# First attention: denominators from ones beside V, two chunks of heads per output tile

### What does this kernel compute?

```python
x = x + _L0_attn_ref(_layernorm(x, axis=-1), L0_attn_W_qkv, L0_attn_W_out)
x = x + _L0_ffn_ref(_layernorm(x, axis=-1), ...)

# _L0_attn_ref
qkv = jnp.einsum('bti,oi->bto', x, W_qkv)
...
q = _apply_rope(q, cos_sin)
k = _apply_rope(k, cos_sin)
scores = jnp.einsum('bhqd,bhkd->bhqk', q, k) / np.sqrt(HEAD_DIM).astype(np.float32)
causal = jnp.tril(jnp.ones((Tlen, Tlen), dtype=bool))
scores = jnp.where(causal[None, None], scores, -jnp.inf)
attn = jax.nn.softmax(scores, axis=-1)
o = jnp.einsum('bhqk,bhkd->bhqd', attn, v)
o = o.transpose(0, 2, 1, 3).reshape(Bsz, Tlen, D_MODEL)
return jnp.einsum('bti,oi->bto', o, W_out)
```

### What does the change do?

The tile of ones goes. V's tile, 32 columns per head, holds two chunks in turns: columns 0 to 15 take the 8 values of V at the place of the chunk's parity b and zeros at the other, and columns 16 to 31 the same with ones for values. So one product gives numerator and denominator, and two chunks are summed into one output tile. A shuffle on VectorE brings the denominators to the numerators' rows; logarithm, exponential, normalization and output projection are then done twice per sequence in place of four times (the projection: two products per half in place of four). V's copy out of PSUM becomes two copies. In every engine's list the steps are placed anew, and the second normalization's statistics move one period later, which adds a period at the end.

```diff
-        w_out = sb("w_out", [128, CHUNKS, 128])
+        w_out = sb("w_out", [128, 2, 128])
-        ones = sb("ones", [128, 32])
+        den = sb("den", [128, T])
-        oT = sb("oT", [128, CHUNKS, T])
+        oT = sb("oT", [128, 2, T])
+        def v_half(i, b):
+
+            return v[i][:].rearrange("p t (e b j) w -> p (t e) b j w", e=2, b=2)[:, :, b]
+
-            for p in range(SEQS - 2, SEQS + 2):
+            for p in range(SEQS - 2, SEQS + 3):
                 period(p, p % 2)
...
-            nc.gpsimd.memset(v[0][:], 0.0).then_inc(const_set, 1)
-            nc.gpsimd.memset(v[1][:], 0.0).then_inc(const_set, 1)
-            nc.gpsimd.memset(ones[:], 1.0).then_inc(const_set, 1)
+            for i in range(2):
+                nc.gpsimd.memset(v[i][:, :, :, 0:16], 0.0).then_inc(const_set, 1)
+                for b in range(2):
+                    for cols, value in ((slice(16, 24), 1.0 - b), (slice(24, 32), float(b))):
+                        nc.gpsimd.memset(v_half(i, b)[:, :, :, cols], value).then_inc(const_set, 1)
...
-                if c > 0 or live(s - 1):
-                    pe.wait_ge(oT_set, count(s, 4, c - 1))
-                for half in range(2):
-                    for kt in range(2):
-                        for j in range(4):
-                            h = 4 * c + j
-                            lhs = v[par][:, kt, h, :] if half == 0 else ones[:]
-                            dst = bank_o[32 * j:32 * j + 32, half * T + kt * 128:half * T + 256]
-                            src = probs[:, h % 8, 0:256] if kt == 0 else probs[:, h % 8, 256:384]
-                            last = nc.tensor.matmul(dst, lhs, src, start=(kt == 0), stop=(kt == 1), skip_group_check=True)
+                if c == 2 or c == 0 and live(s - 1):
+                    pe.wait_ge(oT_set, count(s, 2, c // 2 - 1))
+                for kt in range(2):
+                    for j in range(4):
+                        h = 4 * c + j
+                        src = probs[:, h % 8, 0:256] if kt == 0 else probs[:, h % 8, 256:384]
+                        last = nc.tensor.matmul(bank_o[32 * j:32 * j + 32, kt * 128:256], v[par][:, kt, h, :], src,
+                                                start=(c % 2 == 0 and kt == 0), stop=(c % 2 == 1 and kt == 1), skip_group_check=True)
                 last.then_inc(o_mm, 1)
...
-                for c in range(CHUNKS):
-                    last = nc.tensor.matmul(bank_m[:, i * 128:(i + 1) * 128], oT[:, c, i * 128:(i + 1) * 128],
-                                            w_out[:, c, :], start=(c == 0), stop=(c == CHUNKS - 1))
+                for e in range(2):
+                    last = nc.tensor.matmul(bank_m[:, i * 128:(i + 1) * 128], oT[:, e, i * 128:(i + 1) * 128],
+                                            w_out[:, e, :], start=(e == 0), stop=(e == 1))
...
                     if k % 2 == 0:
                         scores(p, k, par)
-                    if k in (0, 3, 8) and live(p):
-                        spread(p, 1 + (k + 1) // 4)
-                    if k == 13 and live(p + 1):
-                        spread(p + 1, 0)
-                    if k == 12 and live(p - 1):
-                        weigh(p - 1, 0, 1 - par)
-                    if k in (0, 4, 8) and live(p - 2):
-                        weigh(p - 2, 1 + k // 4, par)
-                    if k == 2 and live(p - 1):
-                        transpose_max(p - 1)
-                    if k in (4, 7) and live(p - 1):
-                        place_max(p - 1, k // 7, 1 - par)
-                    if k in (11, 12) and live(p - 2):
-                        project_out(p - 2, k - 11)
+                    if live(p):
+                        if k in (0, 2, 8):
+                            spread(p, {0: 1, 2: 2, 8: 3}[k])
+                        if k == 11:
+                            project_v(p, par)
+                    if live(p - 1):
+                        if k == 1:
+                            transpose_max(p - 1)
+                        if k in (3, 9):
+                            place_max(p - 1, k // 9, 1 - par)
+                        if k == 13:
+                            weigh(p - 1, 0, 1 - par)
+                    if live(p - 2):
+                        if k in (0, 6, 10):
+                            weigh(p - 2, {0: 1, 6: 2, 10: 3}[k], par)
+                        if k in (14, 15):
+                            project_out(p - 2, k - 14)
                     if live(p + 1):
-                        if k == 1:
+                        if k == 2:
                             transpose_x(p + 1)
-                        if k == 5:
+                        if k == 4:
                             project_qk(p + 1, 1 - par)
-                        if k == 6:
+                        if k == 7:
                             project_swapped(p + 1, 1 - par)
-                    if k == 14 and live(p):
-                        project_v(p, par)
+                        if k == 12:
+                            spread(p + 1, 0)
...
+            def align_den(s, e):
+
+                dve.wait_ge(o_mm, count(s, 4, 2 * e + 1))
+                if e == 1 or live(s - 1):
+                    dve.wait_ge(logd_set, count(s, 2, e - 1))
+                dve.sem_inc(dve_held, 1)
+                nc.vector.stream_shuffle(den[:], bank_o[:, 0:T], [16 + i % 16 for i in range(32)]).then_inc(den_set, 1)
...
+                    if k == 12 and live(p - 2):
+                        normalize(p - 2, 1)
                     if k % 2 == 0 and live(p):
                         row_max(p, k, par)
...
+                    if live(p - 2):
+                        if k in (1, 11):
+                            align_den(p - 2, k // 11)
+                        if k == 3:
+                            normalize(p - 2, 0)
...
-                    if k == 12 and live(p - 1):
-                        invert_den(p - 1, 0)
-                    if k in (0, 4, 8) and live(p - 2):
-                        invert_den(p - 2, 1 + k // 4)
+                    if k in (1, 11) and live(p - 2):
+                        invert_den(p - 2, k // 11)
```

More of the change, by code:

```diff
@@ L213, in attention_stage @@
         o_mm = sem("o_mm")
+        den_set = sem("den_set")
         logd_set = sem("logd_set")
@@ L311, in period @@
                         mask(s, h)
[L312 to L315, removed]
+                    if k == 6 and live(p - 3):
+                        pool.wait_ge(rstd2_set, count(p - 3, 1))
+                        norm_apply(p - 3, z[:, rows(p - 3), :], mean_var2, rstd2, z_centred, z_set)
+                    if k == 8:
+                        add_rotated(p)
+                    if k == 9:
+                        low_part(p)
+                    if k == 14 and live(p + 2):
                         pool.wait_ge(rstd_set, count(p + 2, 1))
@@ L319, in period @@
                         norm_apply(p + 2, xn[:], mean_var, rstd, xn_centred, xn_set)
[L320 to L323, removed]
             periods(pool, period)
@@ L329, in _ @@
             pe.wait_ge(const_in, 16 * N_CONST)
-            pe.wait_ge(const_set, 4)
+            pe.wait_ge(const_set, 11)
             pe.wait_ge(sel_set, 1)
@@ L335, in transpose_x @@
                 if live(s - 2):
-                    pe.wait_ge(v_set, count(s - 2, 1))
+                    pe.wait_ge(v_set, 2 * count(s - 2, 1))
                 elif live(s - 1):
@@ L360, in project_v @@
                 else:
-                    pe.wait_ge(v_set, count(s - 1, 1))
+                    pe.wait_ge(v_set, 2 * count(s - 1, 1))
                 for i in range(TILES):
@@ L463, in weigh @@
                 if c == 0:
-                    pe.wait_ge(v_set, count(s, 1))
-                if c > 0 or live(s - 1):
-                    pe.wait_ge(oT_set, count(s, 4, c - 1))
-                for half in range(2):
-                    for kt in range(2):
-                        for j in range(4):
-                            h = 4 * c + j
-                            lhs = v[par][:, kt, h, :] if half == 0 else ones[:]
-                            dst = bank_o[32 * j:32 * j + 32, half * T + kt * 128:half * T + 256]
-                            src = probs[:, h % 8, 0:256] if kt == 0 else probs[:, h % 8, 256:384]
-                            last = nc.tensor.matmul(dst, lhs, src, start=(kt == 0), stop=(kt == 1), skip_group_check=True)
+                    pe.wait_ge(v_set, 2 * count(s, 1))
+                if c == 2 or c == 0 and live(s - 1):
[6 more added lines that the diff above has]
+                                                start=(c % 2 == 0 and kt == 0), stop=(c % 2 == 1 and kt == 1), skip_group_check=True)
                 last.then_inc(o_mm, 1)
@@ L489, in project_out @@
             def project_out(s, i):
-                pe.wait_ge(oT_set, count(s, 4, 3))
+                pe.wait_ge(oT_set, count(s, 2, 1))
                 if i == 1:
@@ L584, in add_max @@
```

(87 more changed lines are left out.)

### What does the profiler show before the change?

One profiled execution on the slowest core, in us unless ns is written; L12 is line 12 of the kernel. 1 busy time (PEld: TensorE's weight loads), 2 busy tenths in 40 slices (PEclk: granted clock), 3 DMA queues, 4 the chain that ended last, 5 costly groups with the idle time before them and its releaser, 6 DMA issues. The chain is left out here.

```text
span 2598.7 us, 82086 instructions
## 1 busy us (share of the span) xinstructions
PE 2373.4 (91%) x29440; PEld 1847.1 (71%) x29440; DVE 1638.8 (63%) x3922; ACT 1386.9 (53%) x2865; POOL 964.8 (37%) x1608
## 2 busy tenths in 40 slices
PE   5899999999957999999999969869999999999699
PEld 3566666666635777777777749847777777777599
DVE  3676666766635666666666637656666666666377
ACT  2666666666643445544555538625545555544376
POOL 2454454554423333333333305433333333333055
PEclk8999999999987999999999979969999999999899
DMA  3000000000010000000000001100000000000001
GB/s 102 2 1 0 0 0 0 0 0 0 1 33 1 2 1 0 0 0 0 0 0 0 1 15 31 47 5 2 1 0 0 0 0 0 0 0 1 15 27 38
DMA packets 32033, 21.15 MB, mean 8 GB/s; under 512 B 3604, under 2 KB 30016, under 8 KB 31808
## 3 DMA queue, kind: packets, MB, share of 16 engines
q1 hardware_dynamic: 31936, 19.86, 2.6%
HBM read 10.94 MB, written 8.39 MB: 7 GB/s over the span
## 5 line engine op out<-in xcount | busy, mean ns | idle before, releaser
L757 POOL TENSOR_TENSOR b_unit<-b_rot_c,b_rot_s 128x256 f32<-128x256 f32 x512 | 363.3, 731 | 742.5 <-DVE b_rot_s L1058 538.1
L555 DVE TENSOR_REDUCE a_row_max<-quad 128x2 f32<-128x256 f32 (+1 forms) x512 | 260.8, 551 | 142.2 <-PE quad L446 142.1
L276 POOL TENSOR_SCALAR_AFFINE_SELECT a_probs<-a_probs 128x256 f32<-128x256 f32 x512 | 199.0, 407 | 322.0 <-ACT a_probs L649 321.8
L1157 ACT ACTIVATE b_log_den<-bank 128x256 f32<-128x256 f32 x256 | 98.6, 385 | 392.0 <-PE bank L925 390.8
L1057 DVE TENSOR_TENSOR b_rot_c<-bank,b_tab_c 128x512 f32<-128x512 f32 x256 | 176.4, 689 | 197.1 <-ACT b_sq_all L1169 197.1
L1082 DVE TENSOR_TENSOR b_oT<-bank,b_inv_den 128x256 f32<-128x256 f32 x256 | 108.7, 424 | 262.1 <-ACT b_inv_den L1161 262.1
L649 ACT ACTIVATE a_probs<-quad 128x768 f32<-128x768 f32 x256 | 206.6, 807 | 103.7 <-PE quad L422 99.5
L1169 ACT ACTIVATE b_sq_all<-bank 128x512 f32<-128x512 f32 x256 | 152.0, 594 | 197.7 <-PE bank L815 189.6
L1021 DVE TENSOR_REDUCE b_row_max<-quad 128x4 f32<-128x512 f32 (+1 forms) x256 | 198.7, 818 | 84.0 <-PE quad L877 84.0
L1150 ACT ACTIVATE b_probs<-quad 128x1280 f32<-128x1280 f32 x128 | 158.5, 1238 | 128.5 <-PE quad L907 128.4
L925 PE MATMUL bank<-b_probs,b_v 128*64 128x192 f32 (+1 forms) x2048 | 195.6, 312 | 5.7 <-DVE b_oT L1082 5.7
(11 more groups left out here) (181 smaller groups left out, 6437.6 us busy)
## 6 DMA issues: line engine op xcount, KB each, us to landing
out<-c_res SPq DMA_DIRECT2D x64, 128.0 KB, 1.8
xa<-L_attn_x_dram SPq DMA_DIRECT2D x32, 128.0 KB, 2.1
a_sel_raw<-a_sel_dram SPq DMA_DIRECT2D x1, 1024.0 KB, 7.1
b_sq_all<-b_w_qk_dram SPq DMA_DIRECT2D x2, 512.0 KB, 3.6
c_w<-c_w_dram SPq DMA_DIRECT2D x2, 342.0 KB, 3.0
b_rope<-b_rope_dram SPq DMA_DIRECT2D x1, 512.0 KB, 3.6
b_sq_all<-b_w_v_dram SPq DMA_DIRECT2D x2, 256.0 KB, 3.9
b_w_o<-b_w_o_dram SPq DMA_DIRECT2D x2, 256.0 KB, 3.6
```

Of the source, the lines that this page charges most:

```text
L276: nc.gpsimd.affine_select(out=diag, in_=diag, pattern=[[0, 2], [1, 128]], compare_op=ALU.is_ge, fill=0.0, base=0, channel_multiplier=-1).t ...
L555: nc.vector.tensor_reduce(row_maxs[par][:, i, h:h + 2], pair_s[:, :, cols], AX.X, ALU.max).then_inc(max_set, 1)
L757: nc.gpsimd.tensor_tensor(g["unit"][u][:, half, :], g["rot_c"][u % 2][:, half, :], g["rot_s"][u % 2][:, 1 - half, :], ALU.add).then_inc(s_ ...
```

### How long did it take before?

| | |
|---|---|
| median of 3 runs | 2597.31 us (2595.87 to 2602.07) |
| profiled execution | 2600.35 us, its span 2598.7 us |
| TensorE busy in the span | 2373.4 us (91%) |
| VectorE busy | 1638.8 us (63%) |
| ScalarE busy | 1386.9 us (53%) |
| GpSimd busy | 964.8 us (37%) |
| products with V of the first attention, first and last | 66.6 and 757.9 us from the start |

### Faster or slower?

The edit saved 1.1% of the run time.

The changed kernel takes 2566.07 us (2559.22 to 2585.96, 4 runs) against 2596.59 us before; the ratio is 0.9891, 95% interval 0.9842 to 0.9939. Measured again beside the later experiments it took 2569.15 us against 2598.25 us, 0.9895 (0.985 to 0.994).

What follows compares the result with a forecast made beforehand. TensorE bounds the first attention at 22.1 us per sequence. Loops and lengthened pairs (17.5 us), chain (1 us) and buffer waits (half a microsecond) make about 19 us, saving about 97 us, less 2 to 3 us: 2502 us, range 2465 to 2542 us.

Steps and rivals of the forecast that it cites:

- TensorE work removed: First attention, per sequence: products with the ones (3.1 us) and half the output projection (about 0.45 us twice) leave TensorE.
- The new period: First attention's time per sequence after the change: about 19 us, 3 us less than before.
- eight loops of scores and row maximum: First attention: pairs of heads waiting for their row maximum start 2.04 us apart; eight per sequence make 16.3 us.
- the chain of the second denominators: Second half's products with V, shuffle, logarithm, exponential, normalization, ahead of a row maximum on VectorE: 1 us lost per sequence.
- an exponential that waits for its buffer: First attention: exponentials waiting for a buffer freed in the same step cost half a microsecond per sequence.
- pairs lengthened by work: First attention: pairs whose other work exceeds the 2.04 us loop raise 16.3 us to about 17.5 us per sequence.
- The smaller terms: Second half's chain 1 us, exponentials' buffer wait half a microsecond, shuffle priced as a 423 ns normalization, extra period 2 to 3 us.
- The shuffle: VectorE, first attention: two shuffles replace two normalizations of 423 ns per sequence, estimated at the same price.
- The extra period at the end: One more, nearly empty period at the end of the first attention costs 2 to 3 us.
- The clock, taken as unchanged: TensorE's granted clock in the first attention: the prediction has no term for a change in it.

### Why was the prediction right in direction and too large?

The forecast was faster, 2502 us with a range of 2465 to 2542 us; the measured time is 2566 us, faster, but outside the range. The main cause: at full clock 3.35 us of TensorE's work per sequence went, but 1.95 us of it came back as TensorE's waits; the longest, 1.34 us per sequence, is for VectorE's split of the row maxima, which the forecast's sum had put at nothing. So the period, the time per sequence, fell only from 21.97 to 20.57 us, 45 us over 32 sequences. TensorE's granted clock, which the forecast took as unchanged, fell as well and took about 13 us back. A period 1.57 us longer than forecast is 50 us over 32 sequences; with the clock that is nearly all of the 64 us missed.

*TensorE work removed, forecast about 4 us per sequence.* Right in kind, a little large: 3.35 us. The forecast added up distances between starts of operations; why less busy time went was not measured.

*The new period, forecast 19 us.* This step failed. The sum took eight loops of scores and row maximum at 2.04 us as the floor (16.3 us), let TensorE's own work lengthen some pairs of heads (to 17.5 us), and added 1 us for the chain of the second denominators and half a microsecond for an exponential that waits for its buffer. Measured are 16.4 us of floor, 1.4 us for pairs lengthened by work, 0.67 us of waiting for an exponential, and 2.12 us in the first two pairs, for which the sum had no term. There stands the split of the row maxima: VectorE cuts them into three bf16 parts, by five small operations that depend on one another (1.36 us), and TensorE transposes the parts. The rewritten order asks for the transposed maxima before the scores of the second pair rather than after them, so TensorE waits 1.34 us for the split and 0.73 us more before the maxima are placed. With four of the five operations left out (a coarser shift of the scores) the first wait fell to 0.18 us, the period to 19.43 us and the kernel to 2519.44 us, beside 2569.15 us for the changed kernel; some 36 us of that is the shorter period, the rest the clock, which stayed at 1.00. So the split was on the path. The Trainium skill, on its page "VectorE: DVE Perf Modes", section on the TRN2 errata, says that an operation reading SBUF pays a fixed cost however small it is. The trace is in line with that: these operations on 32 elements per partition take 0.18 to 0.33 us, the shuffle of 256 elements, which reads PSUM, 0.45 us; no run here measures the fixed part by itself.

*Where the step stands is not the whole cause.* With the transposition put back behind the second pair's scores the kernel took 2577.51 us, and TensorE waited for the next row maximum instead. Row maximum, split and shuffle stay on VectorE, in order, whichever of them TensorE waits for.

*The smaller terms.* The chain of the second denominators, put at 1 us, costs TensorE no wait: VectorE waits 1.54 us for its last exponential, but TensorE still has work at that time. The exponential was put at half a microsecond and TensorE waits 0.67 us for one; but that one stands on ScalarE behind a copy that waited 1.76 us for GpSimd, and not for a buffer, so the size came out near by luck. These terms in part made up for the one that was missing. The shuffle was put at the price of a normalization (423 ns) and took 445 ns. The extra period at the end was put at 2 to 3 us; from the last product with V to the end the trace after takes 1842 us and the one before 1841 us.

*The clock, taken as unchanged.* This was the second failure, by omission. Before, the clock in the steady part was 1.00, with 1.92 us of idle time in a period of 21.97 us. After, TensorE idles 3.87 us of each 20.57 us in several short waits, the longest 1.34 us, and from 340 to 600 us its mean granted clock is 0.92, between its levels of 2.4 and 1.2 GHz: of each three periods there one takes 20.57 us and the two others 21.52 and 22.75 us. With useless products in part of the waits the clock stayed at 1.00, the period at 20.56 us, and the kernel took 2556.41 us beside 2569.15 us, so about 13 us is what the clock cost. The changed kernel's runs also spread over 25 us, and the slowest has the lowest mean clock (0.936 at 2586.36 us, 0.952 at 2560.86 us); with the useless products they spread over 8 us. The Trainium skill, "TensorE: Matmul & The Clock Gate", section on a second failure mode, tells of a kernel where frequent short idling between groups of matmuls made the clock swing between its two levels. The trace agrees: with no wait over 1.34 us the mean clock of a stretch of 20 us is now 1.00, now 0.83.

*The orders.* The forecast treated the new orders as given and asked only what they cost. With the new arithmetic in the old orders the kernel took 2658.31 us: the output projection then waits 1.6 us per sequence for the last normalization, the period is 22 us as before, and the clock falls to 0.90 in the steady part. In the old orders, as tried, the arithmetic gains nothing; what the new orders give with the old arithmetic is open.

What stays open: which property of TensorE's waits brings its clock down. The changed kernel itself kept 1.00 from 160 to 340 us with the same waits with which it lost it later. The kernel with the transposition put back had no wait over 0.8 us and its clock still fell (0.91 from 300 to 560 us); with the split cut short the longest wait was 0.7 us and the clock held.

### What carries over to other kernels?

When work is taken off the engine that sets the pace, follow the serial path that remains, operation by operation over all engines that it crosses, and look for strings of small dependent operations in it. Here moving the waiting step gained nothing, while leaving out four of five operations gave 1.14 us back in each period. Price a rewritten order by what each step waits for at its new place, not only by the sum of work per step. And where a change makes TensorE idle more, look at its granted clock too: here the loss was about 13 us.

### What was not expected of the hardware?

More work made the kernel faster: with three products per sequence that nobody reads it took 2556.41 us in place of 2569.15 us, and the granted clock from 300 to 560 us was 1.00 rather than 0.95. And the clock fell to 0.83 or 0.84 in single stretches of 20 us with no wait over 1.34 us, after it had stayed at 1.00 for 180 us with the same waits.
